# An attention and mixture-of-experts block on one core: expert indices read into registers a step earlier, a second rotary buffer, VectorE's norms ahead of the router, results emptied by VectorE, and GpSimd's gathers and scatters at other positions

## The chip, the cores and the metric

The kernel runs on one core of one Trainium2 chip. The metric is the device time of one execution in microseconds (us). The engines of the core are called by their short names where the profile does: PE (TensorE, matrix multiplications; PEld is its weight loading), DVE (VectorE), ACT (ScalarE), POOL (GpSimd) and SP (SyncE, which only issues transfers).

## The reference, cut to what matters

One transformer block over 16 sequences of 512 tokens with 256 channels. `mod` gives each sequence a shift, a scale and a gate for each half of the block.

```python
h = _layernorm(x) * (1 + ca) + sa
x = x + ga * attention(h)            # 16 heads of 16 channels, rotary on q and k, softmax, projection
h = _layernorm(x) * (1 + cb) + sb
x = x + gb * ffn(h)

# ffn: sigmoid router, 4 groups of 4 experts, best 2 groups, best 4 experts per token
scores = sigmoid(h @ gate_kernel)    # 16 experts
topk_idx, topk_weight = ...          # 4 experts per token, weights normalised, times 2.5
y = sum over the 4 experts of weight * (silu(h @ w_gate[e]) * (h @ w_up[e])) @ w_down[e]
shared = (silu(h @ sw_gate) * (h @ sw_up)) @ sw_down
return y + shared
```

## The kernel before, in words

**Iterations and positions.** Every engine has its own program, written out by loops over 19 iterations b (16 sequences and 3 more to drain the pipeline) and, in each, over POS = 16 positions e. Engines meet only through semaphores, and each one works strictly in the order of its program. Iteration b does the attention of sequence b, the second norm, router and shared experts of sequence b-1, and the routed experts of a pair of sequences that went through the router before.

**Positions 0 to 5 (the ring).** The maxima of the scores are found: `max_item` on PE writes two banks of scores, by turns S[0],S[1] and S[2],S[3]. ACT empties four pairs of banks per position into bf16 tiles in `pt` (`copy_pair`, L810), which DVE then halves four times with maxima (`fold`, L1356) and reduces (L1362); the other items DVE reduces out of the bank itself (`maximum`, L1341). An item may be written when the one two before it has been emptied; `copy_pair` of position e waits for the fold of position e-2's tiles.

**Positions 6 and 7.** Q, K and V of the next sequence (`qk`, `v_proj`). DVE rotates Q at 6 and K at 7 (`rope`, L1449, L1457, L1460), both into the two tiles `rope_a` in `on`. ACT writes a rounded copy (`part_copies`, L844), POOL subtracts it (`remainders`, L599), ACT copies the rest. K's rotation waits for POOL's subtraction of Q's. SP writes the parts out to memory (`write_parts`) and reads them back as rows of `qs` and `ks` (`stack`, positions 11 and 14).

**Positions 8 to 13.** Three groups of four score tiles at 8 to 11, two at 12 and 13: PE writes scores into S[0] to S[2] (`scores_times_v`, L1105), ACT takes the exponential (L821), PE multiplies by V into S[3] (`times_v`, L1117). The first group's third tile uses S[2], out of which K's rotation reads. After every fourth group DVE empties S[3] (`norm`, L1392 and on); the next group of `times_v` waits for that. Position 14 has the last norm (TAIL), 15 the projection and the residual (PROJ).

**A step of an expert at each position.** `gate_up` on PE (L958) multiplies 256 tokens by an expert's gate and up weights. For a routed step the expert's address is read from the table `te` by `pe.value_load` (two loads, L952) at the start of `gate_up`. ACT takes tanh (L760), DVE multiplies twice (`gated` L1295, `times_up` L1301), PE transposes (`turn_inner`), ACT copies, PE multiplies by the down weights into Y one position later (`down`, L1014). A routed result is copied to `yst` by `result_out` and stored: ACT does the copy (L792) at positions 0 to 4, 14 and 15, DVE (L1316) at 8 to 13 (`on_vector`) and in the iterations from 16 on. Tokens of the next step are read from memory to `hin` by ACT's queue (`load_tokens`, two steps ahead), turned by PE and copied to `hT` (L767, L1308). There are 192 routed steps, 24 for a pair of sequences, beginning at position 3 of iteration 3.

**The norms and the router.** For b below 16, DVE takes the statistics of the second norm at position 0 and needs POOL's `rstd` (a power, L603) for the rows at position 1 (`second_rows`, L1419). POOL modulates these rows (L610, L613) after position 3. The router of sequence b-1 is on DVE at 8 and 9 (`group_scores`, `group_ranks`, `pick_experts`). In even iterations the slots of a pair follow (`ranks_out`, `slots`, which ends in `idx`, L1590). The first norm of sequence b+2 has its statistics at position LN1_STATS, its rows at LN1_ROWS, its turn at LN1_TURN and its split in two parts (`split_h1`, L1432, L1435) at LN1_SPLIT.

**POOL's transfers.** In even iterations 32 indirect scatters (L628) put tokens into the slots of their experts. In odd iterations from 5 and even ones from 6, 16 gathers of two indirect transfers each (L649) fetch results, and each is weighed on POOL (L662, L664, L666; every fourth also L670 and an added store L674). The lists `scatters` and `gathered` say at which position POOL's program has which; `rstd` stands ahead of them in the same position.

## Time and profile before

| | |
|---|---|
| time, median of 3 runs | 2638.02 us (2634.65 to 2639.12) |
| the profiled execution's own time | 2634.74 us |
| its span from first to last instruction | 2632.9 us |
| PE busy | 2116.5 us (80%) |
| DVE busy | 1535.5 us (58%) |
| ACT busy | 1364.2 us (52%) |
| POOL busy | 1096.0 us (42%) |
| mean granted clock of PE | 0.907 of full speed |

A busy share is an average over stages of different kinds. The chain that ended last is short and covers only the end of the execution, so the reading below goes by what PE waited for and by single positions. Times in a timeline or a window are us from the start of the span. A position is taken to begin where the first matmul of its `gate_up` starts.

### The profile page before, as it was taken

The page shows a single profiled execution, that of the slowest core. Times are in us where ns is not written, and L with a number is a line of the kernel's source. Part 1 is how long each engine was busy: PE and PEld are TensorE (multiplying, and loading weights), DVE is VectorE, ACT ScalarE, POOL GpSimd, SP SyncE. Part 2 cuts the span into 40 slices and gives each one's busy share as a digit, 9 for nine tenths or more (in the row PEclk, how much of TensorE's full clock was granted, in tenths as well). Part 3 has the DMA queues.
Part 4 walks back from the last instruction along what each step waited for, and adds up shares of the span by engine and source line. Part 5 has one row for each costly group of instructions (what it writes and reads, how often), then busy time and mean ns, then how long its engine had stood idle before and what let it go on. Part 6 is the DMA issues. An engine that isn't in the chain of part 4 may idle for free. (4 is left out here: it accounts for less than half of the span.)

```text
span 2632.9 us, 34209 instructions
## 1 busy us (share of the span) xinstructions
PE 2116.5 (80%) x10096; PEld 1172.9 (45%) x10112; DVE 1535.5 (58%) x3213; ACT 1364.2 (52%) x2419; POOL 1096.0 (42%) x964
## 2 busy tenths in 40 slices
PE   4678886888988788898888888898888888796880
PEld 3224232454554445454454445445454545455660
DVE  5536575647574755656565755647575655736442
ACT  1465664565556556565556556565656555551110
POOL 1012015102526624374426624275434724717575
PEclk8588897999989899999989999898999989998995
DMA  3655424252626345262724535272624526324553
GB/s 103 163 114 192 75 59 121 77 118 65 174 65 146 105 109 154 83 167 70 179 69 133 129 91 172 69 175 60 158 98 127 132 65 183 97 79 131 169 161 92
DMA packets 229405, 311.23 MB, mean 118 GB/s; under 512 B 28512, under 2 KB 205024, under 8 KB 222320
## 3 DMA queue, kind: packets, MB, share of 16 engines
q1 hardware_dynamic: 95856, 137.03, 21.0%
q10 hardware_dynamic: 100096, 96.49, 12.5%
q0 software_dynamic: 33280, 75.53, 10.8%
q8 instruction: 93, 1.52, 0.2%
q14 instruction: 80, 0.66, 0.1%
HBM read 169.95 MB, written 138.48 MB: 117 GB/s over the span
## 5 line engine op out<-in xcount | busy, mean ns | idle before, releaser
L821 ACT ACTIVATE pt<-S 128x512 f32<-128x512 f32 x1024 | 550.6, 601 | 206.3 <-PE S L1105 198.0
L810 ACT ACTIVATE pt<-S 128x1024 bf16<-128x1024 f32 x384 | 385.6, 1026 | 154.2 <-PE S L1081 116.3
L958 PE MATMUL GU<-w_s,hT 128*128 x1376 | 374.4, 419 | 103.6 <-issue 86.9
L1081 PE MATMUL S<-ks,qs 96*128 96x512 bf16 x1024 | 332.4, 434 | 146.7 <-DVE mx L1341 59.5
L1105 PE MATMUL S<-qs,ks 98*128 98x512 bf16 x1024 | 323.8, 393 | 76.2 <-DVE on L1460 47.5
L1295 DVE SCALAR_TENSOR_TENSOR ff<-ff,GU 128x256 f32<-128x256 f32 x234 | 98.1, 419 | 455.7 <-ACT ff L760 455.1
L1356 DVE TENSOR_TENSOR pt<-pt 128x2048 bf16<-128x2048 bf16 (+3 forms) x384 | 351.4, 915 | 9.3
L958 PEld LDWEIGHTS GU<-w_s,hT 128*128 128x128 f32 x1376 | 270.6, 206 | 192.0 <-issue 156.6
L628 POOL DMA_INDIRECT hs<-rows,idx x256 | 251.8, 983 | 187.5 <-DVE idx L1590 97.3
L1117 PE MATMUL S<-pt,v_s 128*32 128x512 f32 x2048 | 287.0, 629 | 37.6 <-DVE nrm L1392 37.6
L760 ACT ACTIVATE ff<-GU 128x256 f32<-128x256 f32 x234 | 89.6, 383 | 393.7 <-PE GU L958 393.7
L1014 PE MATMUL Y<-w_s,inT 128*128 (+1 forms) x1024 | 280.5, 404 | 10.5 <-ACT inT L784 10.4
L599 POOL TENSOR_TENSOR on<-on,parts 128x512 f32<-128x512 f32 x64 | 75.2, 1185 | 499.4 <-ACT parts L844 499.4
L1105 PEld LDWEIGHTS S<-qs,ks 98*128 98x128 bf16 x1024 | 94.5, 98 | 387.8 <-ACT pt L821 258.1
L649 POOL DMA_INDIRECT gat<-ys,idx x224 | 228.2, 1019 | 87.7 <-issue 71.3
L1081 PEld LDWEIGHTS S<-ks,qs 96*128 96x128 bf16 x1024 | 88.5, 104 | 313.0 <-ACT pt L810 141.6
L1014 PEld LDWEIGHTS Y<-w_s,inT 128*128 128x128 f32 x1024 | 190.6, 202 | 53.5 <-issue 30.8
L1341 DVE TENSOR_REDUCE mx<-S 128x2 f32<-128x1024 f32 x128 | 156.0, 1218 | 60.0 <-PE S L1081 59.9
L603 POOL TENSOR_TENSOR rstd<-ve,mhalf 128x4 f32<-128x4 f32 x32 | 33.2, 1036 | 373.9 <-DVE ve L1413 373.8
L844 ACT ACTIVATE parts<-on 128x512 bf16<-128x512 f32 x128 | 77.1, 626 | 171.5 <-DVE on L1460 146.0
L958 PE MATMUL GU<-w_s,hf 128*128 128x256 f32 x496 | 140.4, 434 | 5.7 <-ACT hf L826 5.7
L610 POOL TENSOR_TENSOR rows<-rows,both 128x1024 f32<-128x1024 f32 x16 | 46.1, 2880 | 226.6 <-PE T L1124 226.5
(182 smaller groups left out, 3130.4 us busy)
## 6 DMA issues: line engine op xcount, KB each, us to landing
ys<-yst ACTq DMA_DIRECT2D x192, 256.0 KB
hin<-hs ACTq DMA_DIRECT2D x176, 256.0 KB
part_rows<-parts SPq DMA_DIRECT2D x64, 384.0 KB, 2.7
qs<-part_rows SPq DMA_DIRECT2D x192, 128.0 KB
ks<-part_rows SPq DMA_DIRECT2D x192, 128.0 KB
hs<-yst SPq DMA_DIRECT2D x8, 1536.0 KB, 13.5
xl<-x SPq DMA_DIRECT2D x16, 512.0 KB, 5.1
xa<-x SPq DMA_DIRECT2D x16, 512.0 KB, 3.8
```

The source lines that it names most:

```text
L628: pool.indirect_dma_start(hs[p % 2], at, rows[:, j // TOPK, :], None).then_inc(s_sc[j // (GATHERS // 2)], 16)
L649: pool.indirect_dma_start(gat[:, g % 2, t, :], None, ys[p % 2], at).then_inc(s_gt[g % 2], 16)
L810: act.activation(tiles_b[e % 2][:, 2 * j:2 * j + 2, :], S4[:, lo:lo + 2, :], ACT.Copy).then_inc(s_ra, 1)
L821: act.activation(pt[:, g % 2, j, :], S[s % 3], ACT.Exp, scale=SM_SCALE).then_inc(s_ex, 1)
L958: mm = pe.matmul(gate_ups[gate_up_bank(n)][:, t * C:(t + 1) * C], tokens[t][c], w_s[:, bass.ds(weights_at[n][t] + c * C, C)], start=(c == ...
L1014: mm = pe.matmul(Y[:, t * C:(t + 1) * C], inT[m % 2][:, t * P:(t + 1) * P], w_s[:, bass.ds(weights_at[m][t] + 2 * C, C)], start=(m == term ...
L1081: mm = pe.matmul(banks[j], qs[0:ROWS, h, q * P:(q + 1) * P], ks[0:ROWS, h, :], start=True, stop=True)
L1105: pe.matmul(S[s % 3], ks[0:ROWS + SHIFT_ROWS, h, kt * P:(kt + 1) * P], qs[0:ROWS + SHIFT_ROWS, h, :], start=True, stop=True).then_inc(s_st, 1)
L1117: mm = pe.matmul(O[32 * j:32 * j + 32, :], v_s[:, b % 2, kt, h * VW:h * VW + 32], pt[:, g % 2, j, :], start=(kt == 0), stop=(kt == TT - 1))
L1295: dve.scalar_tensor_tensor(ff[n % 2][:, :, :], ff[n % 2][:, :, :], 1.0, gu[gate_up_bank(n)][:, :, 0, :], ALU.add, ALU.mult).then_inc(s_fd, 1)
L1341: dve.tensor_reduce(mx[:, 2 * k:2 * k + 2], S4[:, lo:lo + 2, :], AX.X, ALU.max, negate=True).then_inc(s_rd, 1)
L1356: dve.tensor_tensor(tiles[:, :, 0:n], tiles[:, :, 0:n], tiles[:, :, n:2 * n], ALU.max).then_inc(s_fo, 1)
```

## The change

It does the following, and nothing that is computed changes.

- `columns_of` reads the two addresses of the next routed step right behind this position's `gate_up`, instead of at the start of the next one.
- Q is rotated into two tiles of `pt`, K into the two of `on`. K's rotation no longer waits for POOL's work on Q; ACT's exponential of the third score tile now does. K's two rounds of ACT copies go from the end of position 8 to the middle of 8 and of 9.
- The norms that fall late in a position (`late`) stand ahead of the router on DVE.
- `on_vector` is true everywhere but at position 6: DVE empties Y at positions 0 to 4, 14 and 15 too.
- `load_tokens` goes from ACT's queue to SP's.
- First norm of b+2: statistics 9 to 10, rows 10 to 11, turns 10, 11 to 12, 13, split 12 to 14, there behind the last norm; `proj_evac` waits for the split, since both use `hf`.
- Slots of a pair one position later; scatters from 11, 12, 13, 15 to 12, 13, 14, 15; gathers from 4, 5, 10 to 15 (odd) and 0 to 5 (even) to 8 to 15 (odd) and 8 to 11 (even).
- In the draining iteration 16 the router's parts and the scatters stand up to two or three positions later, and `base` of the last sequence has a buffer of its own.

```diff
@@ L66 @@
...
 EXP_GROUPS = {8: 3, 9: 3, 10: 3, 11: 3, 12: 2, 13: 2}
-LN1_STATS, LN1_ROWS, LN1_TURN, LN1_SPLIT = 9, 10, (10, 11), 12
+LN1_STATS, LN1_ROWS, LN1_TURN, LN1_SPLIT = 10, 11, (12, 13), 14
 TAIL, PROJ = 14, 15
@@ L90 @@
...
-    return (4, 5, 8, 9, 10, 10, 11, 12) if b < NB else (3, 4, 4, 4, 5, 5, 6, 6)
+    return (4, 5, 8, 9, 11, 11, 12, 13) if b < NB else (3, 4, 4, 5, 7, 7, 8, 9)
@@ L100 @@
...
-    return (6, 8) if b < NB else (7, 8)
+    return 6, 8
@@ L137 @@
...
+def position_behind(b, e):
+    return (b, e + 1) if e + 1 < POS else (b + 1, 0)
 def step_before(b, e):
@@ L167 @@
...
-    return e in EXP_GROUPS or b >= NB
+    return e != QKV_SLOT
@@ L282 @@
...
                    .rearrange("p (j n) -> p j n", n=N) for i in (0, 8 - FOLDED)]
-        rope_a, rope_b = (on[:, 0, :], on[:, 1, :]), nrm[:, :]
+        rope_a, rope_b = ((pt[:, 0, 2, :], pt[:, 0, 3, :]), (on[:, 0, :], on[:, 1, :])), nrm[:, :]
+        base_tmp = [tmp[:, :, :], pt[:, 1, 0, :].rearrange("p (t c) -> p t c", t=2)]
         v_heads = [[v_s[:, i, t:t + 2, 0:H * VW].rearrange("p t (h d) -> p t h d", h=H) for t in (0, 2)]
@@ L522 @@
...
+            def load_tokens(r):
+                p, s = divmod(r, PAIR_STEPS)
+                if r >= PAIR_STEPS * NPAIR or s < HIN:
+                    return
+                sp.wait_ge(s_tt, r - HIN + 1)
+                scattered(sp, p)
+                src = hs[p % 2].rearrange("(s t p) c -> s p t c", p=P, t=2)[s]
+                sp.dma_start(hin[r % HIN][:, :, :], src).then_inc(s_hin[r % HIN], 16)
             def iteration(b):
...
                 for e in range(POS):
+                    turned = routed_next(b, e)
+                    if turned is not None:
+                        load_tokens(turned + HIN)
                     if e == 0:
@@ L595 @@
...
                     pool.wait_ge(s_pa, k + 1)
-                    dst = rope_a[r] if which == 0 else parts[:, 2, r, :]
-                    pool.tensor_tensor(dst, rope_a[r], parts[:, which, r, :], ALU.subtract).then_inc(s_pp, 1)
+                    dst = rope_a[t][r] if which == 0 else parts[:, 2, r, :]
+                    pool.tensor_tensor(dst, rope_a[t][r], parts[:, which, r, :], ALU.subtract).then_inc(s_pp, 1)
@@ L703 @@
...
                 if b % 2 == 0 and 2 <= b <= NB:
-                    scatters = {11: range(0, 8), 12: range(8, 16), 13: range(16, 24), 15: range(24, GATHERS)}
+                    scatters = {12: range(0, 8), 13: range(8, 16), 14: range(16, 24), 15: range(24, GATHERS)}
                     if b == NB:
-                        scatters = {6: range(GATHERS)}
+                        scatters = {8: range(GATHERS)}
                 if b % 2 and b >= 5:
-                    gathered = {4: [0], 5: [1], 10: [2, 3], 11: [4, 5], 12: [6, 7], 13: [8], 14: [9], 15: [10]}
+                    gathered = {8: [0], 9: [1], 10: [2, 3], 11: [4, 5], 12: [6, 7], 13: [8], 14: [9], 15: [10]}
                 if b % 2 == 0 and b >= 6:
-                    gathered = {e: [11 + e] for e in range(6)}
+                    gathered = {8: [11], 9: [12, 13], 10: [14], 11: [15, 16]}
                     if b == NB:
@@ L766 @@
...
-            def load_tokens(r):
...
@@ L816 @@
...
                         act.wait_ge(s_fo, steps_of_folds * (b + 1) - FOLD_STEPS * (1 - g))
+                    if j == 2 and g == 0 and b + 1 < NB:
+                        act.wait_ge(s_pp, PART_STEPS * (b + 1) + 4)
                     if j == 0 and g >= 2:
@@ L841 @@
...
                         act.wait_ge(s_prow[1 - t], 32 * (n + t))
-                    act.activation(parts[:, which, r, :], rope_a[r], ACT.Copy).then_inc(s_pa, 1)
+                    act.activation(parts[:, which, r, :], rope_a[t][r], ACT.Copy).then_inc(s_pa, 1)
...
                 act.wait_ge(s_pj, 2 * b + c + 1)
+                if b + 2 < NB:
+                    act.wait_ge(s_hs1, 4 * (b + 2) + 4)
                 act.activation(hf[:, c, :], S[2 + c], ACT.Identity, scale=mod(b, GA + c),
@@ L881 @@
...
                         inner_out(*inner)
-                    if turned is not None:
-                        if b < NB:
-                            tokens_out(turned)
-                        load_tokens(turned + HIN)
+                    if turned is not None and b < NB:
+                        tokens_out(turned)
                     if result is not None and not on_vector(b, e):
...
                         copy_pair(b, e, 1)
+                    if e == V_SLOT + 1 and more:
+                        part_copies(b + 1, 1, 0)
+                    if e == V_SLOT + 2 and more:
+                        part_copies(b + 1, 1, 1)
                     for g in gs[1:2]:
@@ L906 @@
...
                         exp_group(b, g)
-                    if e == V_SLOT + 1 and more:
-                        part_copies(b + 1, 1, 0)
-                        part_copies(b + 1, 1, 1)
                     if 1 <= b <= NB and e == logits_back:
@@ L932 @@
...
             weights_at = {}
+            def columns_of(b, e):
+                n, (_, k) = STEP[b, e], step_at(b, e)
+                p, s = divmod(k, PAIR_STEPS)
+                pe.wait_ge(s_rp, ROUTE_OPS * p + EXPERTS_KNOWN)
+                weights_at[n] = [pe.value_load(te[0:1, p % 2, 2 * s + t:2 * s + t + 1], min_val=2 * WSLOT,
+                                               max_val=(SLOTS - 1) * WSLOT) for t in range(2)]
@@ L947 @@
...
                 else:
-                    p, s = divmod(k, PAIR_STEPS)
-                    pe.wait_ge(s_rp, ROUTE_OPS * p + EXPERTS_KNOWN)
-                    weights_at[n] = [pe.value_load(te[0:1, p % 2, 2 * s + t:2 * s + t + 1], min_val=2 * WSLOT,
-                                                   max_val=(SLOTS - 1) * WSLOT) for t in range(2)]
                     pe.wait_ge(s_te, k + 1)
@@ L1207 @@
...
                         gate_up(b, e)
+                    if following is not None:
+                        columns_of(*position_behind(b, e))
                     if b >= NB and inner:
@@ L1319 @@
...
                 dve.wait_ge(s_y, STEP[f + 1, SHARED_POS[2 * half + 1]] + 1)
-                if half == 0 and f:
-                    dve.wait_ge(s_rt, RT_STEPS * (f if f < NB - 1 else NB))
+                room = base_tmp[f == NB - 1]
+                if half == 0 and f and f < NB - 1:
+                    dve.wait_ge(s_rt, RT_STEPS * f)
                     if f >= 2:
-                        dve.wait_ge(s_rp, ROUTE_OPS * (f // 2 if f < NB - 1 else NPAIR))
+                        dve.wait_ge(s_rp, ROUTE_OPS * (f // 2))
+                if half == 0 and f == NB - 1:
+                    dve.wait_ge(s_pv, GRP * NB)
                 dve.wait_ge(s_half, 16 * f + 16)
...
                     dve.wait_ge(s_bs, k)
-                dve.tensor_tensor(tmp[:, :, :], y2, gate_half[:, :].unsqueeze(1).broadcast_to([P, 2, C]),
+                dve.tensor_tensor(room, y2, gate_half[:, :].unsqueeze(1).broadcast_to([P, 2, C]),
                                   ALU.mult).then_inc(s_bs, 1)
...
                 x1 = xa[:, 2 * half:2 * half + 2, :]
-                dve.tensor_tensor(x1, x1, tmp[:, :, :], ALU.add).then_inc(s_bs, 1)
+                dve.tensor_tensor(x1, x1, room, ALU.add).then_inc(s_bs, 1)
@@ L1438 @@
...
                 b0, b1 = qkb_s[:, 2 * t:2 * t + 1], qkb_s[:, 2 * t + 1:2 * t + 2]
+                turned_to = rope_a[t]
                 k = 6 * t
...
                     if t:
-                        dve.wait_ge(s_pp, PART_STEPS * n + 3 + r)
+                        if later(n):
+                            dve.wait_ge(s_pj, 2 * (n - 1))
+                            dve.wait_ge(s_pp, PART_STEPS * n)
                     elif later(n):
-                        dve.wait_ge(s_pj, 2 * (n - 1))
-                    dve.scalar_tensor_tensor(rope_a[r], S[2 * t], b0, c0[:, :], ALU.add,
+                        dve.wait_ge(s_fo, steps_of_folds * n - FOLD_STEPS)
+                    dve.scalar_tensor_tensor(turned_to[r], S[2 * t], b0, c0[:, :], ALU.add,
                                              ALU.mult).then_inc(s_rope, 1)
@@ L1457 @@
...
                     dve.wait_ge(s_rope, ROPE_STEPS * n + k + 2)
-                    dve.tensor_tensor(rope_a[r], rope_a[r], rope_b, op).then_inc(s_rope, 1)
+                    dve.tensor_tensor(turned_to[r], turned_to[r], rope_b, op).then_inc(s_rope, 1)
                     k += 3
@@ L1682 @@
...
                             split_maxima(b, 0)
+                    for quad in late:
+                        norm(b, quad)
                     if 1 <= b <= NB and e == router_a:
@@ L1696 @@
...
                         evacuate_h1(1, e - 3, T[:, :])
-                    for quad in late:
-                        norm(b, quad)
                     if e == idx_at and routes is not None:
@@ L1708 @@
...
                             ln_stats(b + 2, xl, st1, mv1, ve1, s_ln1)
-                        if e == LN1_SPLIT:
-                            dve.wait_ge(s_v, 2 * b + 4)
-                            split_h1(b + 2)
                     if b == 0:
@@ L1721 @@
...
                         norm(b, Q4 - 1)
+                    if e == LN1_SPLIT and b + 2 < NB:
+                        dve.wait_ge(s_v, 2 * b + 4)
+                        split_h1(b + 2)
                     if e == PROJ and attends:
...
```

## Rows read from the trace of the kernel before

**Rows 1.** Waits of PE: who for whom, us in total, times, longest.

```profile
PE GU L958 <- issue: 86.9, 119, 1.6
...
PE S L1105 <- DVE on L1460: 47.5, 15, 3.4
PE S L1117 <- DVE nrm L1392: 37.6, 15, 5.3
...
PE S L958 <- DVE hT L1308: 9.8, 15, 2.5
PE GU L958 <- DVE hT L1308: 9.7, 16, 0.8
```

**Rows 2.** Windows: length; busy PE, PEld, DVE, ACT, POOL; granted clock; DMA share; GB/s.

```profile
1159.64:1229.56 69.92, 58.32 (x254) 36.46 (x255) 53.54 (x77) 36.94 (x55) 41.69 (x32) 0.90 0.31 87
1229.56:1245.07 15.51, 11.36 (x50) 6.13 (x51) 9.05 (x25) 9.70 (x21) 2.27 (x2) 0.89 0.36 119
1245.07:1259.33 14.26, 10.95 (x57) 4.62 (x58) 8.40 (x40) 8.93 (x18) 4.51 (x4) 0.91 0.42 132
1270.89:1281.65 10.76, 9.85 (x58) 4.75 (x59) 8.02 (x25) 7.56 (x15) 5.04 (x5) 1.00 1.02 160
1310.72:1378.71 67.99, 58.25 (x254) 36.21 (x255) 48.45 (x77) 36.89 (x55) 18.36 (x15) 0.90 0.27 90
```

**Rows 3.** Timeline of PE, positions 7 to 9 of iteration 8.

```profile
1221.61 1.89 PE L1014 MATMUL Y<-w_s,inT 128*128 128x256 f32 x8
...
1235.57 0.60 PE L1105 MATMUL S<-qs,ks 98*128 98x512 bf16 x2 [3.35 <-DVE on L1460]
...
1236.71 3.32 PE L1014 MATMUL Y<-w_s,inT 128*128 128x256 f32 x8
...
1257.06 1.93 PE L1117 MATMUL S<-pt,v_s 128*32 128x512 f32 x8 [2.61 <-DVE nrm L1392]
...
1270.89 1.99 PE L958 MATMUL GU<-w_s,hT 128*128 x8 [0.95 <-issue]
...
1273.46 1.06 PE L1117 MATMUL S<-pt,v_s 128*32 128x512 f32 x8
```

**Rows 4.** The register loads in front of the gate-up matmuls, ns min/median/max.

```profile
L952 PEldq TENSOR_LOAD <-te x384: 293/302/1042, 447.2 to 2566.4; - x192
```

**Rows 5.** Timeline of DVE and POOL, from iteration 8 to the next.

```profile
1191.33 7.05 DVE L1356 TENSOR_TENSOR pt<-pt 128x2048 bf16<-128x2048 bf16 x4
...
1211.85 2.73 DVE L1356 TENSOR_TENSOR pt<-pt 128x2048 bf16<-128x2048 bf16 x4
...
1275.21 1.11 POOL L628 DMA_INDIRECT hs<-rows,idx  x1 [14.40 <-DVE idx L1590]
...
1315.06 0.96 POOL L628 DMA_INDIRECT hs<-rows,idx  x1 [0.30 <-issue]
1317.19 1.05 POOL L603 TENSOR_TENSOR rstd<-ve,mhalf 128x4 f32<-128x4 f32 x1 [1.18 <-DVE ve L1413]
...
1324.90 1.38 DVE L1419 TENSOR_SCALAR rows<-xa,mv,rstd 128x256 f32<-128x256 f32 x4
```

**Rows 6.** Timeline of POOL: first and last gathers of iteration 9, scatter of iteration 16.

```profile
1408.47 1.03 POOL L649 DMA_INDIRECT gat<-ys,idx  x1 [0.19 <-issue]
...
1453.90 0.96 POOL L649 DMA_INDIRECT gat<-ys,idx  x1 [0.30 <-issue]
1460.57 1.04 POOL L664 TENSOR_TENSOR gat<-gat,wk 128x512 f32<-128x512 f32 x1 [5.71 <-DMA gat<-ys,idx]
...
2411.84 1.45 POOL L628 DMA_INDIRECT hs<-rows,idx  x1 [0.30 <-issue]
```

**Rows 7.** Groups by line with their shapes: DVE's copies, the split.

```profile
L1316 DVE COPY yst<-Y 128x512 f32<-128x512 f32 x105 | 72.6, 691 | 95.2 <-PE Y L1014 91.4
...
L1435 DVE TENSOR_TENSOR h_lo<-hf,h_hi 128x512 fp32r<-128x512 f32 x32 | 20.5, 678 | 0.0
L1432 DVE CAST h_hi<-hf 128x512 fp32r<-128x512 f32 x32 | 19.9, 664 | 0.2
```

More of the change, by code:

```diff
@@ L767, in tokens_out @@
                 act.activation(hT[r % 2][:, :, :].rearrange("p c n -> p (c n)"), T[:, :], ACT.Copy).then_inc(s_te, 1)
-            def load_tokens(r):
-                p, s = divmod(r, PAIR_STEPS)
-                if r >= PAIR_STEPS * NPAIR or s < HIN:
-                    return
-                act.wait_ge(s_tt, r - HIN + 1)
-                scattered(act, p)
-                src = hs[p % 2].rearrange("(s t p) c -> s p t c", p=P, t=2)[s]
-                act.dma_start(hin[r % HIN][:, :, :], src).then_inc(s_hin[r % HIN], 16)
             def inner_out(b, e):
```

## The prediction

> **What bounds the kernel now.** I read first what PE waited for, then windows of single positions, then the timelines around the largest waits, and last POOL's own timeline.
>
> PE's largest wait by name is "issue" in front of `gate_up`: 86.9 us in 119 pieces, 0.73 each, and in the draining iterations the same place waits 9.8 and 9.7 us "for hT" in 31 pieces. Next come the score tile that waits for K's rotation (47.5 us, 15 times) and the first product with V that waits for the norm (37.6 us, 15 times) [rows 1].
>
> The windows show where PE is the bound and where it isn't. Position 11 of iteration 8 has three score groups and takes 10.76 us with PE busy for 9.85 at the full clock of 2.4 GHz and no other engine above 8.1. Positions 8 and 9 have three groups too, and take 15.51 and 14.26 at a mean clock of 0.89 and 0.91: the two waits and what they do to the clock. ACT's 9.70 and DVE's 9.05 at position 8 say that about 10 is within reach. In positions 0 to 7 (69.92 us in iteration 8, 67.99 in 9) DVE is busy for 53.5 and 48.4, ACT for 36.9 in both, PE for 58.3: three engines in turn, with DVE closest to a bound of its own [rows 2].
>
> The timeline gives the clock's share. Right after K's wait the same eight down matmuls take 3.32 us that took 1.89 before it; after the norm's wait the eight products with V take 1.93 against 1.06 [rows 3]. Both are the step from 2.4 to 1.2 GHz, and both follow an idle PE.
>
> **The change, part by part**, with its effect on the time.
>
> *K's rotation* (-47.5, -20). It can start when its matmuls and DVE are ready and not behind POOL; its 4 us then end before the third tile is asked for, so I take the whole 47.5 [rows 1]. The work behind it gets back 3.32 - 1.89 = 1.43 us, 15 times, 21; I take 20 (bounds 0 and 21) [rows 3]. What is late next is ACT's third exponential, which now waits for POOL's work on Q; that ends before the first two exponentials do. K's ACT copies are moved, not added: ACT's 9.70 at position 8 become 8.6, its 8.93 at 9 become about 9.5, under the 10 of PE [rows 2]. Without that cover they would cost their excess over PE, under 1 us a position.
>
> *The norm ahead of the router* (-33, -13). The wait of 2.5 us each goes, but DVE's transpose still has to follow the last product, so I leave 0.3 of each: 37.6 - 4.5 = 33. The clock gives 1.93 - 1.06 = 0.87, 15 times, 13 (bounds 0 and 13) [rows 1, 3]. The norm's 2 us now delay the router instead; what covers them is DVE's idle time, 2.7 of 10.76 us even at position 11 with the slots beside it [rows 2]. Without that cover the 2 us would come back at each position 10, up to 30.
>
> *Register loads* (-70, -11). Two loads lie in front of each routed step, 302 ns in the median, up to 1042 [rows 4]. Now the PE sequencer starts them with a product with V (1.06 us) and a tile in flight and still comes 0.95 late; behind `gate_up` it has 1.99 us of matmuls in flight, some 0.9 more [rows 3]. So the median gap closes and the long loads keep some: four fifths of 86.9 is 70 (bounds 0, if it only moves, and 87) [rows 1]. In the draining iterations 0.63 us stand in 31 places; hT's copy ends only shortly before, so I take 0.35 each, 11 (bounds 0 and 19.5) [rows 1].
> The Trainium skill, "DMA: Bandwidth & Descriptors", section "Latency and other measured facts", puts the floor of such a load at about 600 ns. The trace disagrees, with 293 as its least and 302 as its median [rows 4]. By the page two loads would be 0.6 us longer than in the trace, the gap of 0.73 would close by little over 0.1, the gain would be 16 instead of 70, and the sum 2570.
>
> *POOL's gathers out of positions 0 to 5* (-10). Beside POOL's arithmetic the four steps of a fold take 7.05 us and alone 2.73 [rows 5]. The gathers are what differs between the halves 69.92 and 67.99: 1.9 us, in five even iterations, 10 [rows 2] (bounds 0, and 22 if all of 7.05 - 2.73 counted each time). `modulate` stays, and its folds stay slow.
>
> *DVE's copies* (+12). At 0 to 4, 14 and 15 a copy of 0.691 moves to DVE [rows 7]. At position 0 it stands in front of a maximum that PE waits for: 0.69 in 13 iterations, 9, and 3 for the folds of 4 and 5. ACT gains nothing that counts, since its next copy waits for PE. Bounds 0 and 0.69 x 5 x 13 = 45.
>
> *Positions 14 and 15* (+17). The copy stands in front of the last norm, for which the projection waits, and the split (2 x 0.664 and 2 x 0.678) in front of the projection's way out of its banks [rows 7]. PE had about 2 us of room there; I take 1.2 us in 14 iterations. Bounds 0 and (0.69 + 2.68) x 14 = 47.
>
> *Tokens' transfers to SP's queue* (0). ACT is not the bound, and SP, which now waits for PE's turning of tokens in each position, has behind it only transfers that are due a position or more later (`stack` is due at the next iteration's 0). Bounds: a gain of nothing, and a microsecond for each iteration, 13.
>
> *POOL's queue* (+54). This is the wait that takes the place of those removed. Second halves get shorter by some 10 us (7.6 for K and the norm, 2.7 for loads, less 1.2), but POOL's work is all pushed into them. DVE asks for POOL's `rstd` at position 1. Now it asks 1324.90 - 1229.56 = 95.3 us after position 8 began, and had it at 1318.24, because the 32 scatters ran from 1275.21 to 1316.02, 40.8 us [rows 2, 5]. After the change it asks at about 85.5. POOL has `rstd` of the first norm at position 10, behind statistics that follow a norm, so at 36; then in an even iteration three gathers with their weighing, 15 us (nine take 1454.86 - 1408.47 = 46.4 with their closing parts [rows 6]), until 51; scatters until 92; `rstd` at 93.2: 7.7 us late, 8 in four iterations. Iteration 14 has no first norm and comes 4.5 late. In odd ones nine gathers and a weighing need 48.8 from 36 on: `rstd` at 86, 1 late, or 6.5 with a landing of the gather that is awaited for 5.71 us as now [rows 6]; I take 3, five times. Iterations 2 and 4 have no gathers: 1 late each. Together 32 + 4.5 + 15 + 2 = 54. Bounds 0 and, with 5.71 more in each of the 12, 122.
>
> Sum: -47.5 - 20 - 33 - 13 - 70 - 11 - 10 + 12 + 17 + 54 = -121.5. From the profiled execution's own 2634.7 us that gives 2513. The median of the runs shown stands 3.3 above it, so the forecast is 2516 us, 4.6% faster.
>
> **The rivals.**
>
> *POOL is never late* (2462). If POOL overtakes the estimate, or the second halves shorten less at the right place, the 54 falls away. For it: POOL is busy for 42% only. Against it: its own work from position 10 on adds up to more than the positions last. 0.13.
>
> *The gap only moves, and the clock stays down* (2619). The loads stop PE's sequencer just as long behind `gate_up` (+70) and short idle times elsewhere keep the clock at its lower level after them (+33). For it: clock 0.90 in both first halves, where these waits do not stand [rows 2]. Against it: the 1.00 of position 11 with a gap of 0.95 in front of it [rows 2, 3]. Each alone gives 2586 and 2549. 0.14.
>
> *POOL's issues slow down, slower than before* (2670). One indirect transfer that POOL issued took 1.45 instead of 0.96 us [rows 5, 6]. All of them now stand beside DVE's norms, splits and added copies. At 0.49 more for the 7 x 32 scatters and 5 x 18 gathers in front of an awaited `rstd`, 314 in all, 154 us come on top. It decides from 121.5 / 314 = 0.39 us more each. Against it: 31 of the 32 in iteration 8 kept a pitch of 1.27 beside the same norms and split (40.8 / 32 = 1.27) [rows 5]. 0.09.
> The Trainium skill, "SBUF — State Buffer", section "SBUF: two separate sides", speaks for this one: GpSimd can't write the descriptors of its transfers while a VectorE instruction holds the port pair that both share. The trace agrees in the folds beside POOL's arithmetic, 7.05 against 2.73 [rows 5].
>
> *Nothing measurable*: 0.03. What can be told from no change is about 0.2%, 5 us.
>
> **How the numbers follow.** Forecast 0.61, with a range of its own of 2485 to 2560 (the bounds of loads and POOL's lateness); rivals 0.13, 0.14, 0.09, nothing 0.03. Faster: 0.61 + 0.13 + 0.14 = 0.88; same 0.03; slower 0.09. The range for 8 in 10 runs from 2455 to 2605: it holds the forecast, the first rival and either half of the second, and leaves out the slower one, nothing, and the full second.
>
> **What the changed profile would show.** PE's waits for `on` at L1105 and for `nrm` in front of V's products nearly gone; positions 8 and 9 at 10 to 10.5 us and clock 1.00; "issue" at `gate_up` under 20 us and no like wait at what follows it; `rows` on DVE waiting for POOL's `rstd` about 50 us in all, longest near 8, in odd iterations most; folds of 2.7 us everywhere but beside `modulate`. I am wrong if that wait for `rstd` is above 120 us, if ACT becomes what PE waits for at 8 to 11, or if the first halves grow by more than 2 us.

## The result, and the profile after

The changed kernel takes 2533.9 us in the median (2519.4 to 2537.5, four runs) against 2636.3 for the kernel before beside it (2634.6 to 2639.1). The ratio is 0.9594, with a 95% interval from 0.9561 to 0.9627: 4.1% faster. The forecast was 2516 us, 4.6%. The profiled execution is the quickest of the four, 2519.4 us by itself, with a span of 2517.4.

The first view is again what PE waits for in the changed kernel: who waits for whom, us in total, times, longest.

```profile
PE S L1097 <- DVE mx L1362: 209.8, 66, 21.2
PE S L1097 <- ACT pt L819: 44.3, 65, 2.4
...
PE S L1188 <- DVE on L1424: 23.1, 16, 4.0
PE S L1121 <- ACT pt L832: 21.8, 58, 2.5
...
PE GU L974 <- ACT hT L786: 8.0, 12, 0.8
```

L974 is `gate_up` now, L1097 the scores for the maxima, L1121 the score tiles and L1188 the projection. Three of the waits of [rows 1] are gone: 86.9 us of "issue" in front of `gate_up`, 47.5 for K's rotation (4.0 are left, at L1121 on L1484), and 37.6 for the norm. One has come: PE waits 209.8 us for DVE's maximum, which was 59.5. The second view, DVE's waits, says what DVE itself waits for there.

```profile
DVE ff L1313 <- ACT ff L779: 268.0, 146, 5.8
DVE rows L1440 <- POOL rstd L622: 149.9, 13, 20.1
DVE yst L1334 <- PE Y L1030: 113.2, 83, 4.3
```

`rows` waits 149.9 us for POOL's `rstd`. Before, it waited 15.3 us in all, 14.0 in iteration 3 and 1.2 in 16, and both are still there (15.7 and 1.2), so about 135 us are new. All of it lies in position 1. The windows of the changed kernel answer to [rows 2]: positions 0 to 7 of iteration 8, its positions 8, 9 and 11, and positions 0 to 7 of iteration 9.

```profile
1104.00:1173.70 69.70, 54.78 (x256) 34.71 (x255) 53.23 (x87) 34.26 (x50) 23.74 (x19) 0.93 0.25 70
1173.70:1184.26 10.56, 9.74 (x51) 5.04 (x52) 9.98 (x16) 9.58 (x21) 9.62 (x8) 1.00 0.62 199
1184.26:1193.94 9.68, 9.65 (x57) 4.34 (x56) 4.87 (x19) 8.36 (x18) 3.65 (x4) 1.00 0.44 130
1203.85:1213.70 9.85, 9.82 (x71) 4.81 (x70) 9.13 (x24) 7.45 (x16) 5.79 (x6) 1.00 0.59 139
1242.12:1323.84 81.72, 56.31 (x257) 35.91 (x255) 53.03 (x87) 34.28 (x50) 31.65 (x29) 0.85 0.30 96
```

Positions 8 and 9 went from 15.51 and 14.26 us to 10.56 and 9.68, at the full clock. The whole second half of iteration 8 went from 81.2 to 68.4 us (1242.12 - 1173.70). But the first half of iteration 9 went from 67.99 to 81.72. Three timelines around the border show the place: first POOL, then DVE, then PE.

```profile
1207.95 1.05 POOL L622 TENSOR_TENSOR rstd<-ve,mhalf 128x4 f32<-128x4 f32 x1 [3.45 <-DVE ve L1434]
...
1219.63 1.04 POOL L683 TENSOR_TENSOR gat<-gat,wk 128x512 f32<-128x512 f32 x1 [2.99 <-DMA gat<-ys,idx]
...
1228.82 1.35 POOL L693 DMA_DIRECT2D out<-acc  x1 [0.30 <-POOL acc L689]
1230.47 1.06 POOL L647 DMA_INDIRECT hs<-rows,idx  x1 [0.30 <-issue]
...
1270.43 0.97 POOL L647 DMA_INDIRECT hs<-rows,idx  x1 [0.30 <-issue]
1271.42 1.05 POOL L622 TENSOR_TENSOR rstd<-ve,mhalf 128x4 f32<-128x4 f32 x1
```

```profile
1255.12 0.42 DVE L1319 TENSOR_TENSOR ff<-ff,GU 128x256 f32<-128x256 f32 x1
1272.59 1.38 DVE L1440 TENSOR_SCALAR rows<-xa,mv,rstd 128x256 f32<-128x256 f32 x4 [17.04 <-POOL rstd L622]
1273.88 1.22 DVE L1362 TENSOR_REDUCE mx<-S 128x2 f32<-128x1024 f32 x1
```

```profile
1256.65 0.38 PE L1013 MATMUL I<-ident,ff 128*128 128x128 f32 x2
1275.16 1.89 PE L1097 MATMUL S<-ks,qs 96*128 96x512 bf16 x4 [18.12 <-DVE mx L1362]
```

POOL is at work almost without a break from 1207.95 to the `rstd` at 1271.42 (position 8 began at 1173.70); DVE has nothing else to do from 1255.5 on, since the maximum stands behind `rows` in its order; and PE waits 18.12 us for that maximum, after which the four matmuls take 1.89 us, against 1.03 at full clock. The granted clock is 0.85 in this first half. The chain is the one that the prediction described; it had the scatters begin 51 us after the start of position 8, and they begin at 56.8 (1230.47 - 1173.70). The copies that DVE makes of the bank of results are L1334 now, 190 instead of 105.

### The profile page after: what moved, and what is told of

Read it like the earlier page. It is cut to its first block and busy times, and to the rows that moved or that the text cites. A ratio compares the mean times of both kernels' runs of the same rounds, so it can differ in the third digit from the quotient of the medians.

```text
span 2517.4 us, 34287 instructions
## 1 busy us (share of the span) xinstructions
PE 2031.7 (81%) x10112; PEld 1137.0 (45%) x10112; DVE 1620.6 (64%) x3298; ACT 1314.4 (52%) x2334; POOL 1095.9 (44%) x964
## 5 line engine op out<-in xcount | busy, mean ns | idle before, releaser
L1097 PE MATMUL S<-ks,qs 96*128 96x512 bf16 x1024 | 331.4, 432 | 282.0 <-DVE mx L1362 209.8
L974 PE MATMUL GU<-w_s,hT 128*128 x1376 | 352.1, 401 | 11.5 <-ACT hT L786 8.0
L1121 PE MATMUL S<-qs,ks 98*128 98x512 bf16 x1024 | 322.0, 384 | 37.1 <-ACT pt L832 21.8
L1377 DVE TENSOR_TENSOR pt<-pt 128x2048 bf16<-128x2048 bf16 (+3 forms) x384 | 327.3, 852 | 9.3
L974 PEld LDWEIGHTS GU<-w_s,hT 128*128 128x128 f32 x1376 | 271.0, 202 | 63.3 <-issue 24.9
L1097 PEld LDWEIGHTS S<-ks,qs 96*128 96x128 bf16 x1024 | 87.3, 104 | 447.6 <-DVE mx L1362 241.1
L1133 PE MATMUL S<-pt,v_s 128*32 128x512 f32 x2048 | 274.5, 606 | 0.0
L1030 PE MATMUL Y<-w_s,inT 128*128 (+1 forms) x1024 | 264.6, 386 | 9.1 <-ACT inT L793 6.7
L668 POOL DMA_INDIRECT gat<-ys,idx x224 | 223.0, 996 | 75.6 <-issue 59.1
L1121 PEld LDWEIGHTS S<-qs,ks 98*128 98x128 bf16 x1024 | 92.6, 97 | 349.4 <-ACT pt L832 286.0
L1334 DVE COPY yst<-Y 128x512 f32<-128x512 f32 x190 | 130.8, 688 | 116.4 <-PE Y L1030 113.2
L618 POOL TENSOR_TENSOR pt<-pt,parts 128x512 f32<-128x512 f32 x32 | 42.0, 1313 | 368.6 <-ACT parts L855 368.6
L1030 PEld LDWEIGHTS Y<-w_s,inT 128*128 128x128 f32 x1024 | 179.9, 191 | 48.0 <-issue 29.1
L629 POOL TENSOR_TENSOR rows<-rows,both 128x1024 f32<-128x1024 f32 x16 | 39.0, 2441 | 253.6 <-PE T L1140 253.6
L974 PE MATMUL GU<-w_s,hf 128*128 128x256 f32 x496 | 128.9, 406 | 7.8 <-ACT hf L837 7.8
```

The costliest lines, as they stand in the source:

```text
L668: pool.indirect_dma_start(gat[:, g % 2, t, :], None, ys[p % 2], at).then_inc(s_gt[g % 2], 16)
L974: mm = pe.matmul(gate_ups[gate_up_bank(n)][:, t * C:(t + 1) * C], tokens[t][c], w_s[:, bass.ds(weights_at[n][t] + c * C, C)], start=(c == ...
L1030: mm = pe.matmul(Y[:, t * C:(t + 1) * C], inT[m % 2][:, t * P:(t + 1) * P], w_s[:, bass.ds(weights_at[m][t] + 2 * C, C)], start=(m == term ...
L1097: mm = pe.matmul(banks[j], qs[0:ROWS, h, q * P:(q + 1) * P], ks[0:ROWS, h, :], start=True, stop=True)
L1121: pe.matmul(S[s % 3], ks[0:ROWS + SHIFT_ROWS, h, kt * P:(kt + 1) * P], qs[0:ROWS + SHIFT_ROWS, h, :], start=True, stop=True).then_inc(s_st, 1)
L1133: mm = pe.matmul(O[32 * j:32 * j + 32, :], v_s[:, b % 2, kt, h * VW:h * VW + 32], pt[:, g % 2, j, :], start=(kt == 0), stop=(kt == TT - 1))
```

## The experiments

All ratios are to the kernel before, run beside each kernel; a ratio of 0.01 is 26 us, and gains in us are taken from the ratios where nothing else is said. The first three take one part of the change each into the kernel before.

**The register loads alone.**

```diff
                     if step:
                         gate_up(b, e)
+                    if following is not None:
+                        columns_of(*position_behind(b, e))
```

> The kernel before with one part of the change: the two register loads of a step stand behind gate_up of the step ahead. By the prediction's terms 70 + 11 = 81 us faster (2555 us), 'issue' in front of gate_up under 20 us. By the rival that the gap only moves: no gain, and a like 'issue' wait of some 80 us at another line of PE. By the page's floor of 600 ns a load: 16 us faster.

2510.6 us, ratio 0.9545 (0.9519 to 0.9571), 120 us by the ratio. This one part is as fast as the whole change or faster. "Issue" in front of `gate_up` is gone and stands nowhere else. The busy times of the engines, in the kernel before and in this one:

```profile
PE 2116.5 (80%) x10096; PEld 1172.9 (45%) x10112; DVE 1535.5 (58%) x3213; ACT 1364.2 (52%) x2419; POOL 1096.0 (42%) x964
```

```profile
PE 2061.9 (82%) x10096; PEld 1157.8 (46%) x10112; DVE 1541.2 (62%) x3213; ACT 1363.0 (54%) x2419; POOL 1099.2 (44%) x964
```

The span fell by 127.6 us (2632.9 to 2505.3). Of that, 54.6 is less busy time for the same matmuls, and only 73 is idle time. Position 12 of iteration 8 in the kernel before and in this one shows it where the clock was full all along (length; busy PE, PEld, DVE, ACT, POOL; granted clock):

```profile
1281.65:1289.47 7.82, 7.45 (x43) 3.81 (x43) 4.81 (x10) 5.07 (x11) 5.87 (x7) 1.00 0.54 190
```

```profile
1237.05:1244.24 7.19, 7.19 (x43) 3.78 (x42) 5.32 (x11) 5.16 (x12) 5.67 (x6) 1.00 0.82 254
```

0.63 us less, 0.37 of it idle time and 0.26 busy time. Of the 0.26, 0.10 is `gate_up` itself (1.99 and 1.89 us); the rest is that it now starts before the last matmuls in front of it have ended. The ends of matmuls are modelled in the profile, so the split is rough, and the 0.63 is not. Positions 12 and 13 show the same in the mean of iterations 4 to 15, 7.85 and 7.19 us.

Positions 0, 1 and 2 together fell more, from 27.6 to 23.1 us in the same mean, where the idle time in front of `gate_up` was 3.2 us; the granted clock there rose from 0.89 to 0.95. The group of matmuls from `hT` had 374.4 us, 419 ns each and 103.6 us of idle time in front of it; now it has:

```profile
L966 PE MATMUL GU<-w_s,hT 128*128 x1376 | 348.8, 399 | 11.4 <-ACT hT L771 7.9 <-DVE hT L1318 3.2
```

**K's buffer alone, the norm alone, and both.** K's alone has `rope_a` as in the change, with its waits and with ACT's copies at 8 and 9. The norm's alone moves only the norm of position 9:

```diff
+                    for quad in late if e == router_b else ():
+                        norm(b, quad)
                     if 1 <= b <= NB and e == router_a:
                         group_scores(b - 1)
...
-                    for quad in late:
+                    for quad in late if e != router_b else ():
                         norm(b, quad)
```

> The kernel before with K's rotary buffer of its own and ACT's copies of K at positions 8 and 9, nothing else. By the prediction's terms 47.5 + 20 = 67.5 us faster (2569 us), K's wait at the third tile gone, and the eight down matmuls behind it at the full clock. If the clock does not come back, 47.5 (2589 us). If POOL's rstd at position 1 becomes late already, the wait of rows for it grows above 15.3 us and the gain is less by so much.

> The kernel before with the norm at position 9 ahead of the router's operations of that position, nothing else (the norm at position 10 keeps its place behind them). By the prediction's terms 33 + 13 = 46 us faster (2590 us), the wait of V's products for the norm near 4.5 us instead of 37.6. If the router, now 2 us later, is what PE waits for next, the gain is under 30.

> The kernel before with K's rotary buffer and the norm at position 9 ahead of the router, both, but the register loads at their old place. Alone K's buffer gave 28 us and the norm's place 16, 44 in sum. Theory: they share one wait (with K's wait gone the wait of V's products for the norm grew from 37.6 to 62.0 us, and position 9 by 0.9 us each), so both together give more than the sum: 28 + 16 + 24 = 68 us or more, 2568 us. Rival: each is hidden behind a third thing (ACT's exponentials at positions 8 to 10), and both together give no more than 44 us, 2592 us.

K's buffer alone: 2608.1 us, 0.9895 (0.9874 to 0.9916), 28 us. The norm alone: 2619.9 us, 0.9943 (0.9919 to 0.9967), 15 us. Both: 2554.7 us, 0.9666 (0.9643 to 0.9689), 88 us, twice their sum of 43. With K's buffer alone the wait moved to the norm, from [rows 1]'s 37.6 to

```profile
PE S L1120 <- DVE nrm L1395: 62.0, 15, 5.1
```

Position 8 fell from 15.15 to 11.68 us in the mean and position 9 rose from 14.34 to 15.12. With both parts position 9 takes 11.70. With the norm alone its wait is gone, and part of it stands in front of the next `gate_up`, where the register loads are: 107.3 us of "issue" instead of 86.9.

```profile
PE GU L958 <- issue: 107.3, 131, 2.0
```

**All three on the kernel before**, with its slots, its gathers, its copies and its transfers.

> The same two parts and the register loads ahead, with the slots of the first norm, the router's slots, gathers, copies and transfers of the kernel before. If the parts add up (126 for the loads, 68 for the two): 2442 us, and rows waits for POOL's rstd under 30 us, as POOL starts its scatters at position 11 and has no gathers of even iterations in front of them. If POOL is late here too, because the second halves are 12 us shorter and the scatters end no earlier: a wait of rows above 80 us and a time near 2500.

2401.0 us, 0.9088 (0.9068 to 0.9109): 240 us, 133 us better than the whole change, and 41 below what adding up had given. Of DVE's waits in it, the one for `rstd` is far below the 149.9, though above the 30 that I expected; 16.8 of it are the two waits of iterations 3 and 16 that were there before:

```profile
DVE rows L1432 <- POOL rstd L607: 41.4, 9, 15.6
```

Loads on top of the other two give 0.0578 (152 us), alone 0.0455 (120): here too a part is worth more beside the others. What the change has beside these three parts costs it 133 us.

**The loads taken back in the changed kernel.** `columns_of(b, e)` stands in front of the wait for `hT` again.

> The changed kernel with the two register loads back in front of their own gate_up. By the term measured alone 126 us slower, 2660 us; by the prediction's terms 81, 2615 us. Theory: here less than 126, since rows' wait for POOL (150 us) shrinks by what the second halves grow: positions 8 to 15 grow by some 5 us each time, so 30 to 60 us of the wait go, and the time is 2590 to 2630 us.

2629.7 us, 0.9962 (0.9946 to 0.9977). Without the loads the whole change is worth 10 us, so beside a late POOL they are worth 0.0368, 97 us, less than the 120 alone. `rows` waits 92.6 us for `rstd` here instead of 149.9: the longer second halves hide the difference, as expected, and the time lies at the upper end.

**POOL's queue: `rstd` ahead of the last scatters.**

```diff
-                    scatters = {12: range(0, 8), 13: range(8, 16), 14: range(16, 24), 15: range(24, GATHERS)}
+                    scatters = {12: range(0, 8), 13: range(8, 16)}
...
+                    if b % 2 and 3 <= b < NB and e == 0:
+                        scatter(b // 2 - 1, range(16, GATHERS))
```

> The changed kernel, with scatters 16 to 31 of each pair moved behind POOL's rstd of the second norm (position 0 of the odd iteration) instead of ahead of it. Theory: rows waits for rstd only because POOL's queue holds 32 scatters in front of it, and PE's 209.8 us for the maximum are that wait. In front of positions 1 of the odd iterations it is 15.7 + 2.9 + 20.1 + 17.0 + 16.4 + 18.1 + 11.9 = 102 us; then the time falls by 80 to 100 us, to 2435 to 2455. Rival: the tokens of the pair's first tile, due at position 3, come late instead, since all 32 scatters must have landed: then the stall stands at positions 2 and 3, and under half of the 102 us comes back.

2534.3 us, 0.9610 (0.9588 to 0.9632): no gain at all, and the rival's sign. In PE's waits half of the time for the maximum has gone, to 110.8 us, and this has come:

```profile
PE T L999 <- DMA hin<-hs: 114.8, 8, 18.3
PE S L1099 <- DVE mx L1364: 110.8, 64, 12.9
```

In the odd iterations 7 to 13 position 1 takes 6.6 to 7.9 us instead of 25.3 to 27.6, and position 2 takes 22.8 to 26.4 instead of 6.8 to 8.3. Position 3 needs tokens that are only there when all 32 scatters have landed. So in the odd iterations `rstd` was where the lateness showed first, and behind it stands a second deadline, that of the scatters' end. This order gained nothing; others weren't tried.

**Gathers where they were before**, then the copies as well, then the tokens' transfers as well. All three start from the changed kernel.

```diff
-                    gathered = {8: [0], 9: [1], 10: [2, 3], 11: [4, 5], 12: [6, 7], 13: [8], 14: [9], 15: [10]}
+                    gathered = {4: [0], 5: [1], 10: [2, 3], 11: [4, 5], 12: [6, 7], 13: [8], 14: [9], 15: [10]}
                 if b % 2 == 0 and b >= 6:
-                    gathered = {8: [11], 9: [12, 13], 10: [14], 11: [15, 16]}
+                    gathered = {e: [11 + e] for e in range(6)}
```

> The changed kernel with POOL's gathers in the positions that they had before (odd iterations 4, 5 and 10 to 15, even ones 0 to 5), all else as changed. Theory: what holds rstd (and in the run with rstd ahead the tokens of position 3) is the time at which the 32 scatters end, and that is late because in even iterations gathers stand in front of them: they begin 50 to 61 us after position 8, but 40.9 in iteration 4, which has no gathers. With none in front they end near 81, when rows asks for rstd: the waits at position 1 of iterations 7 to 15 (83.5 us) and some 30 of the 47 in even ones go, the folds beside gathers cost 10 to 20 us again, and the time is 2430 to 2460. Rival: the router's slots, one position later than before, hold the scatters just as long; then position 1 keeps over half of its wait and the time stays above 2490.

> The changed kernel with the gathers and also the copies of the bank of results where they were before (ACT at positions 0 to 4, 14 and 15). Between the run with the gathers back (2465 us) and the one with K, norm and loads alone (2401 us) 64 us are open; copies, slots and the tokens' transfers differ. Theory: the copies are the larger part, since DVE is late at positions 0, 1 and 15 (8.5, 10.4 and 8.8 us against 7.9, 7.8 and 7.6): 30 to 45 us faster than with the gathers back alone, 2420 to 2435 us. By the prediction's term of 12: 2453 us. Rival: the slots do it, and the copies give under 15 us.

> As the run before in this list, with the tokens' transfers issued by ACT again instead of SP. By the prediction's term of 0: the same time within 5 us. Its bound: 13 us faster. What is then left to 2401 us is the price of the slots (first norm, split, router, base one or two positions later).

Gathers back: 2465.4 us, 0.9331 (0.9311 to 0.9351), 69 us better than the changed kernel; position 1 of iteration 9 takes 10.4 instead of 26.2. The time is a little above what I expected. Neither sign of the rival came, but it was close: `rows` keeps 73.4 us of waiting for `rstd`, just under half. The waits of the odd iterations 5 to 15 went from 86.4 to 16.3 us, as the theory had it; those of the even ones only from 46.7 to 39.4, where I had 30 us going. The gathers don't explain these. Copies back as well: 2463.1 us, 0.9345 (0.9322 to 0.9369), no difference, where I had expected 30 to 45 us; the rival holds. Transfers back as well: 2467.2 us, 0.9346 (0.9320 to 0.9373), none either. Positions 0 and 15 did get shorter without the copies (8.9 to 7.7 us at 15), and position 1 longer by as much. So 66 us are left between this last kernel (2467.2) and the one with three parts (2401.0), and these differ in the slots (first norm, split, router and scatters one or two positions later, with what the change does to iteration 16) and in the norms that stand ahead at every position and not at 9 alone. With the 69 of the gathers they make up about the 133 us between the changed kernel and the three-part one. The table gives us after the start of position 8 of iteration 8 (the last columns: of iteration 9, which has gathers in its second half):

```
kernel                    rstd, first norm  first scatter  last scatter  rstd, second norm | iter. 9: rstd, first norm  rstd, second norm
before                                30.2           45.7          85.5               87.6 |                     28.5               88.1
changed                               34.3           56.8          96.7               97.7 |                     34.3               87.9
gathers back                          34.0           40.8          80.7               81.7 |                     34.1               89.4
gathers, copies, transf.              34.0           40.8          80.7               81.7 |                     34.4               92.6
three parts on before                 25.5           36.4          76.4               77.4 |                     25.8               86.3
```

Two rows of POOL stand behind the table, of the kernel with all three taken back and of the one with three parts: the first scatter waits for `idx` of the router, whose slot is one position later in the former.

```profile
1205.63 1.11 POOL L634 DMA_INDIRECT hs<-rows,idx  x1 [5.72 <-DVE idx L1613]
```

```profile
1177.37 1.11 POOL L632 DMA_INDIRECT hs<-rows,idx  x1 [9.84 <-DVE idx L1606]
```

The slots themselves cost little where they stand: positions 10 to 13 take 34.5 against 34.8 us. Most of their price is in position 1, 14.1 against 9.8 us in the mean of iterations 4 to 15, and another 0.7 us each in positions 0 and 2; in `rows`' wait for `rstd` it is 91.2 against 41.4 us. The rows point to POOL's calendar: the first norm's `rstd` is a wall in POOL's queue, gathers of odd iterations stand behind it, and it moved from 25.8 to 34.4. That this alone makes the 66 us is argued and not shown.

**POOL's idle time used.** From the kernel with three parts, two gathers of odd iterations go in front of that wall.

```diff
-                    gathered = {4: [0], 5: [1], 10: [2, 3], 11: [4, 5], 12: [6, 7], 13: [8], 14: [9], 15: [10]}
+                    gathered = {4: [0], 5: [1], 10: [4, 5], 11: [6], 12: [7], 13: [8], 14: [9], 15: [10]}
...
+                    if b % 2 and b >= 5 and e == LN1_STATS:
+                        gathers((b - 5) // 2, [3])
                     if e == LN1_STATS and b + 2 < NB:
                         rstd(b + 2, s_ln1, ve1, rstd1, s_rstd1)
...
                         remainders(b + 1, 1, 0)
+                    if b % 2 and b >= 5 and e == V_SLOT + 1:
+                        gathers((b - 5) // 2, [2])
+                    if more and e == V_SLOT + 1:
                         remainders(b + 1, 1, 1)
```

> K's buffer, the norm at position 9 and the loads ahead, as in the run at 2401 us, and two of the gathers of odd iterations moved from positions 10 to 15 into POOL's idle time at positions 8 and 9 (between K's two pairs of subtractions, and in front of the first norm's rstd). POOL then reaches rstd of position 1 some 10 us sooner, where it came at 86.4 us after position 8 and rows asked near 76; position 1 of the even iterations, 12 to 15 us, should take 7 to 8: 25 to 35 us faster, 2366 to 2376 us. Rival: the gathers at 8 and 9 hold up K's parts and the first norm's rstd; then positions 9 to 11 grow by more than 1 us in odd iterations and the gain is under 10 us.

2393.4 us, 0.9095 (0.9069 to 0.9122): by the ratio no different from 0.9088, and not the 25 to 35 us that I expected. The wait itself is gone: position 1 of iteration 10 takes 8.2 us instead of 15.0, and `rstd` is there 74.9 us after position 8 instead of 86.3. Position 10 of the odd iterations is 12.0 instead of 10.6 us, above the bound of 1 us that I set for the rival, and in the profiled executions the mean iteration fell only from 133.3 to 131.9 us. Both ideas hold in part. The two kernels are the best of the study, and both beat the changed one by 5%.

**The copies where POOL isn't late.** The same kernel with `on_vector` as the change has it.

> The kernel of the run before (POOL's idle time used, 2393 us) with the copies of the bank of results on VectorE in every position but QKV's, as the change has them. Where POOL was late the copies cost nothing (2465 against 2463 us): positions 0 and 15 were 0.7 and 1.3 us longer with them, and position 1, which ended when POOL let it, so much shorter. Theory: they are hidden only by that wait; here, where rstd is not late, they cost their 0.7 + 1.3 us in each of 13 to 15 iterations and some for the slow folds at 4, 25 to 35 us, 2418 to 2428 us. By the prediction's terms (12 for the copies, and of the 17 for positions 14 and 15 the part that is the copy): about 15 us, 2408. Rival: they cost nothing here either, 2393 us.

2448.4 us, 0.9275 (0.9241 to 0.9310): 47 us slower by the ratios, above the 25 to 35 expected, where the same edit made no difference beside a late POOL. Position 0 went from 8.14 to 9.21 us in the mean, 15 from 7.85 to 8.82, and 4 to 6 together from 27.6 to 29.8. Position 0 of iteration 10, first without and then with the copy on DVE:

```profile
1340.18 0.60 PE L1097 MATMUL S<-ks,qs 96*128 96x512 bf16 x2 [1.20 <-DVE mx L1359]
```

```profile
1367.36 0.99 PE L1097 MATMUL S<-ks,qs 96*128 96x512 bf16 x2 [1.85 <-DVE mx L1359]
```

The copy of 0.68 us lengthens the wait for the maximum by 0.65, and the two matmuls behind it take 0.4 more.

## Why the prediction was right, and where it was not

Direction and size held. That the number came so close, 18 us off, is partly luck, two errors against each other: the three parts that remove waits gave 240 us together where the sum had 194.5 (67.5 + 46 + 81), and the rest of the change cost 133 where the sum had 73 (-10 + 12 + 17 + 54).

*Register loads* (-81). Too small as a whole. Right in the draining iterations, whose steps went from 4.49 to 4.16 us, 0.33 where I had 0.35. In the rest the term was too small: 120 us alone, and 152 beside the other parts, since I took only the idle time, and four fifths of it. The gap cost busy time too (54.6 us) and vanished whole, long loads included. The sum had clock terms for K and for the norm and none for the 119 gaps, though at positions 0 to 2 the clock rose with them from 0.89 to 0.95, and none for the 0.26 us of busy time that a gap costs at full clock. My bound of 87 + 19.5 = 106.5 didn't hold it.
The Trainium skill, "DMA: Bandwidth & Descriptors", section "Latency and other measured facts", has a floor of about 600 ns for a load; by it the gain would have been 16 us. The trace after has the same 384 loads at 293 ns at the least and 301 in the median, and the measurement decides.

*K's rotation* (-67.5) *and the norm* (-46). Too large alone and as a pair: 28 and 15 us, and 88 together against 113.5 (with the norm of position 9 alone). Only beside the loads does the sum of both come out, 240 - 120 = 120. I let each wait vanish without asking what the next one behind it was; the answer was the other of the pair, and then the loads. In the whole change all three are gone, and so are their lower clocks: 8 and 9 at 10.56 and 9.68 us and 1.00 in iteration 8, against 10 to 10.5 foretold (11.06 and 9.68 in the mean of iterations 4 to 15).

*POOL's gathers* (-10) *and queue* (+54). This is the step that failed. The mechanism, the place and the chain are those of the text; the wait is 149.9 us, 135 of it new, and not 54. Either is above the 120 that I had named as the mark of being wrong, and above the upper bound of 122. Putting gathers back is worth 69 us net, against 44 in the sum. Three things were mis-sized. Scatters began 5.8 us later (56.8 against 51): the first norm's `rstd` came at 34.3 and not at 36, but from there to the first scatter it took 22.5 us and not 15, with the landings of two gathers in it, 2.99 and 2.69 us, which I had kept for the upper bound. The second halves became 12.8 us shorter in iteration 8 and not 10, so `rows` asked at 81.9 (1255.6 - 1173.7) and not at 85.5. These two are 9.4 us more, and with the 7.7 foretold make the 17.04 of the row. Over the five even iterations with gathers that is 83.5 us instead of 36.5. After odd iterations I had 15 us where 46.7 are measured: `rstd` comes at 88 to 92 us, and was asked for 2 to 5 us sooner than I took. The rest is at iterations 3, 5 and 16, 15.7, 2.9 and 1.2; of these 15.3 stood there before, which leaves 4.5 where I had 2. The bound of 22 for the folds took its 7.05 us from a fold beside `modulate`, and that one still takes 6.85; in iteration 8 those beside gathers took 5.05, 3.77 and 5.34 and take 2.73 now, and all folds together fell by 24 us of DVE's time (351.4 to 327.3).
What I did not see at all is the second deadline behind the first: with `rstd` out of the way the tokens of position 3 wait for the same scatters.

*The slots*. I costed them only at positions 14 and 15, and their effect on POOL only as "`rstd` at 36", not as what it takes away. The kernel that differs from the three-part one in them and in the norms' places shows 66 us, most of it in position 1.

*Positions 14 and 15* (+17). Right in size: PE waits for `on` at the projection for 23.1 us, and 6.9 before, 16 more. But of its two causes only the copy is seen: with the copies back and the split still at 14, position 15 takes 7.7 us, against 7.8 before.

*The copies* (+12). In the changed kernel with its gathers back they cost nothing, as DVE then waits for POOL anyway: 2465 against 2463 us. Where POOL is on time they cost 47, with those at 14 and 15, above the 12 and about the upper bound of 45. A cost that is hidden by a wait is none only as long as the wait is there.

*Tokens' transfers* (0). Right, 2463 against 2467 us.

*The rivals.* That POOL is never late: it is late 13 times, and was twice before. That the gap only moves: no, "issue" at the score tiles is 4.2 us. That POOL's issues slow down: no. Its scatters keep a median of 965 ns (960 before) and the pitch of 1.27 beside norms, copies and the split.
The Trainium skill, "SBUF — State Buffer", section "SBUF: two separate sides", says that GpSimd can't write descriptors while VectorE holds the port pair; in these rows nothing of it is seen in the issue time, and the rival lost.

*The other signs.* Folds of four steps are 2.73 us at position 2, as foretold. The sign that ACT becomes what PE waits for at 8 to 11 came at position 8, if weakly: over iterations 4 to 15 PE waits there for ACT's exponentials 12.3 us in 23 pieces, of 16.3 us of waiting in all at 8 to 11, and position 8 takes 11.1 us where 9 to 11 take 9.6 to 9.8. First halves grew by more than 2 us in odd iterations, 67.99 to 81.72, the third mark of being wrong, and by the same wait.

Open stays how the 66 us of the slots divide between the first norm's place, the router's and the norms' places: none was tried alone. That the lower clock of the first halves has a cost of its own beside the waits wasn't tried.

## What to carry to other kernels

Price a removed wait together with the next one on the same engine: parts that gave 28, 15 and 120 us alone gave 240 together. When a second half gets shorter, list what an engine beside it must have done by its end, with every deadline on that list, before moving more work into it; here 133 of 240 us went back, the most of it in waits for POOL. And test each part of a bundle alone and in the company of the others, because a late engine hides what the rest costs: the copies on VectorE read as free, and cost 47 us once POOL was on time.

## What the runs showed of the hardware

A gap in front of the matmuls can cost PE more than its idle time even at full clock: position 12 lost 0.37 us of idle time and 0.26 us of busy time when the two register loads of 0.3 us each moved behind the matmuls. And gathers whose issue takes 1 us and whose landing is mostly hidden have some landings that aren't: of the nine of iteration 9 in the three-part kernel three were waited for, 2.03, 2.12 and 6.91 us.

```profile
1344.31 1.04 POOL L668 TENSOR_TENSOR gat<-gat,wk 128x512 f32<-128x512 f32 x1 [6.91 <-DMA gat<-ys,idx]
```
